# A graph transformer layer on one core: the prologue rebuilt around batches of four graphs

**Profiler page.** The page is one execution under the profiler, slowest core; times in us unless marked ns, Lnnn a source line. Parts: engine busy times, 40 slices in busy tenths (PEclk is TensorE's granted clock), DMA queues, the critical chain, the costliest instruction groups (busy, mean ns, idle before and its releaser), DMA issues.

```text
span 3101.4 us, 47269 instructions
## 1 busy us (share of the span) xinstructions
PE 2431.1 (78%) x15289; PEld 1757.3 (57%) x15289; DVE 1837.9 (59%) x3753; ACT 1018.2 (33%) x1946; POOL 1923.6 (62%) x1945
## 2 busy tenths in 40 slices
PE   3642389898999898963678787979797979797967
PEld 1110378777777777752456565656465656565644
DVE  1778423333333333326787878787878787878743
ACT  1322111111111111112145454545363636353535
POOL 1330477777777777735766676767676767677702
PEclk9665599999999999986789898989898989898989
DMA  5323344444444444436755555555546464655400
GB/s 128 100 72 123 100 120 120 120 120 119 119 119 120 124 119 119 120 118 208 227 152 161 154 160 160 154 164 148 171 140 183 128 182 135 180 144 178 136 15 8
DMA packets 177396, 416.40 MB, mean 134 GB/s; under 512 B 34148, under 2 KB 86492, under 8 KB 176862
## 3 DMA queue, kind: packets, MB, share of 16 engines
q0 software_dynamic: 105792, 315.51, 35.1%
q1 hardware_dynamic: 60556, 78.30, 8.1%
q10 hardware_dynamic: 10946, 21.49, 2.5%
HBM read 382.28 MB, written 34.11 MB: 134 GB/s over the span
## 4 chain that ended last, share of the span: by engine, by line
PE 33%; DVE 11%; issue 5%; ACT 2%; DMA 1%; POOL 1%; DVEq 0%; ACTq 0%; POOLq 0%
PE banks L1789 22%; PE banks L1773 9%; DVE kv_rows L1598 2%; PE banks L1761 2%; DVE score_raw L1631 2%; DMA kv_rows<-kv_table,kv_stage 1%; DVE prod L1624 1%; DVE x_tile L1742 1%; POOL kv_rows L1479 1%; DVE wide L1688 1%; ACT parts L1566 1%; ACT wide L1565 1%; DVE st L1660 0%; PE banks L1811 0%; DVE wide L1713 0%
## 5 line engine op out<-in xcount | busy, mean ns | idle before, releaser
L1479 POOL DMA_INDIRECT kv_rows<-kv_table,kv_stage x800 | 852.6, 1066 | 295.7 <-issue 211.7
L688 POOL DMA_INDIRECT rows<-hn_table,src_stage x800 | 760.0, 950 | 356.1 <-issue 240.3
L807 PE MATMUL banks<-w_parts,agg 128*125 128x384 f16 x4320 | 757.1, 333 | 0.0
L807 PEld LDWEIGHTS banks<-w_parts,agg 128*125 128x125 f16 x4320 | 587.3, 140 | 110.8
L1773 PE MATMUL banks<-kv_rows,hot_node 128*125 128x264 f32 x1600 | 443.9, 425 | 125.8 <-DVE kv_rows L1598 116.4
L745 DVE TENSOR_TENSOR agg<-banks,agg 128x450 f16<-128x450 f32 x200 | 125.3, 627 | 588.5 <-ACT agg L705 588.5
L1773 PEld LDWEIGHTS banks<-kv_rows,hot_node 128*125 128x125 f32 x1600 | 319.0, 207 | 210.2 <-issue 143.4
L1498 POOL TENSOR_TENSOR parts<-wide,parts 128x500 f16<-128x500 f32 x200 | 243.2, 1227 | 301.7 <-ACT parts L1566 301.0
L705 ACT ACTIVATE agg<-banks 128x450 f16<-128x450 f32 x200 | 111.9, 559 | 722.1 <-PE banks L793 718.0
L1565 ACT ACTIVATE wide<-banks,bn_bias,bn_scale 128x500 f32<-128x500 f32 x320 | 245.1, 766 | 231.7 <-PE banks L1789 227.3
L793 PE MATMUL banks<-hot,rows 128*128 128x108 f16 (+2 forms) x3200 | 216.7, 223 | 110.0 <-DMA rows<-hn_table,src_stage 99.3
(11 more groups left out here) (210 smaller groups left out, 2348.2 us busy)
## 6 DMA issues: line engine op xcount, KB each, us to landing
loc_rows<-node_in_window SPq DMA_DIRECT2D x40, 640.0 KB, 5.8
rows<-hn_table,src_stage POOLq DMA_INDIRECT x800, 3.7
kv_rows<-kv_table,kv_stage POOLq DMA_INDIRECT x800, 3.8
kv_table<-kvo SPq DMA_DIRECT2D x40, 250.0 KB
relation_weights<-res ACTq DMA_DIRECT2D x12, 576.0 KB
bases<-relation_weights ACTq DMA_DIRECT2D x9, 768.0 KB, 9.5
x_in<-in_x SPq DMA_DIRECT2D x20, 250.0 KB
hn_table<-hl SPq DMA_DIRECT2D x20, 250.0 KB
```

Of the source, the lines that this page charges most:

```text
L688: p.indirect_dma_start(out=rows[b % RING][:, k, :], out_offset=None, in_=t["tab"], in_offset=bass.IndirectOffsetOnAxis(ap=stage[q][:, col: ...
L807: m = e.matmul(cps[g % 2][h][0:GN, 0:HC], agg[g % 2][:, pa, kc, r, :], w[:, r, kc, pw, h * HC:(h + 1) * HC], start=(first == 0), stop=(fir ...
L1479: p.indirect_dma_start(out=kv[b % RK][:, k, :], out_offset=None, in_=t["kv"], in_offset=bass.IndirectOffsetOnAxis(ap=stage[h][:, col:col + ...
```

**Starting point.**

- time, median of 3 runs (lowest, highest): 3101.28 us (3101.14 to 3115.52)
- the profiled execution: own time, span: 3102.97 us, 3101.4 us
- PE, DVE, ACT, POOL busy: 78%, 59%, 33%, 62%
- first 360 us: PE, DVE, ACT, POOL busy: 150.76, 224.07, 87.16, 74.45 us
- first gather of the convolution issued: at 341.60 us
- weight product, 72x72 by 72x512: 66.9 us in all, for 48 products

**Task.**

```python
def graph_norm(x, w, b, ms):                      # B = 40 graphs
    xr = x.reshape(B, N // B, D)
    mean = xr.mean(axis=1, keepdims=True)
    sub = xr - mean * ms
    std = jnp.sqrt((sub ** 2).mean(axis=1, keepdims=True) + 1e-06)
    return (w * sub / std + b).reshape(N, D)

def rel_graph_conv(h, src, dst, etype, bases, comb, bias):
    W = jnp.einsum('rb,bio->rio', comb, bases)
    hW = jnp.einsum('nd,rde->rne', h, W)
    msg = hW[etype, src]
    out = jax.ops.segment_sum(msg, dst, num_segments=N) + bias
    return jax.nn.relu(out)

hn = graph_norm(_layernorm(x), gn1_w, gn1_b, gn1_ms)   # the prologue makes hn and W
Q, K, V = (rel_graph_conv(hn, src, dst, etype, ...) for q, k, v)
```

**Patch.** The nodes go in 10 batches of four graphs. POOL loads x and applies the row norm; TensorE turns the rows so that a feature lies on a partition, VectorE takes the graph's statistics along the turned rows, ScalarE applies scale and shift to them, and TensorE turns them back. Weights are stored and read back through the sync queue, in nine pieces (three relations of Q, K or V). The window starts come from 125 list heads spread by a product, and each window's edges are gathered by six indexed transfers straight into a tile. Lines that were removed stand in the listing above; the core of what was added:

```diff
+class Steps:
+    def __init__(self, sem, names):
+        self.sem, self.names = sem, names
+    def at(self, s, name):
+        return s * len(self.names) + self.names.index(name) + 2
+    def before(self, s):
+        return s * len(self.names) + 1
...
+    LONG = ED // GN
+    PG = 4
+    NBT = NG // PG
+    XR = 3
+    WR = 3
+    CHUNKS = [(0,), (1, 2), (3,), (4, 5), (6,), (7, 8), (9,), (10,), (11,)]
...
+        win = early(HB, 9 * LONG, 6 * ROWS, I32).rearrange("p (h a e) -> p h a e", h=2, a=3)
+        wst = sb("weights_back", [128, WR, 3 * KC, D], F32)
+        y = sb("y", [GN, 2, PG, D], F32)
+        nT = sb("normed", [128, 2, KC, PG * GN], F32)
+        DA = Steps(sem("row_norm_steps"), ["stats", "moments", "rinv", "shift"])
+        DB = Steps(sem("graph_norm_steps"), ["stats", "moments", "a", "b", "c", "d", "e", "f", "g", "h"])
+        AB = Steps(sem("graph_apply_steps"), ["std", "apply"])
...
+        yT = lambda k: ps[4 + k // PG][:, (k % PG) * GN:(k % PG + 1) * GN]
+        nT_of = lambda b, k: nT[:, b, k // PG, (k % PG) * GN:(k % PG + 1) * GN]
+        rowsb = t["psum"][0:GN, 6:8, :].rearrange("p b (g d) -> p (b g) d", g=2)
+        single = edges.rearrange("a (e o) -> (a e) o", o=1)
...
             @block.sync
             def _(sp):
                 for k in range(2):
+                    sp.dma_start(dl[:, k, :], dst[k:k + ED].rearrange("(p e) -> p e", p=GN)).then_inc(dloaded, 16)
                 for k, n in enumerate(("gn1_ms", "gn1_w", "gn1_b")):
+                    sp.dma_start(lines[:, k, :], a[n].rearrange("(k p) -> k p", p=128)).then_inc(lp, 16)
+                def store_weights(k):
+                    sp.wait_ge(copied, 4 * (k + 1))
+                    e, cc = k // 4, k % 4
+                    sp.dma_start(t["wdr"].rearrange("r (i c) o -> (r i) c o", i=S)[:, cc * 8:(cc + 1) * 8, e * D:(e + 1) * D],
+                                 res[:, k % 2].rearrange("p a (c o) -> p (a c) o", c=2)).then_inc(stw[k % 2], 16)
+                def load_back(n):
+                    e, q = n // 3, n % 3
+                    for k in range(2):
+                        sp.wait_ge(stw[k], 16 * 2 * (e + 1))
+                    if n >= WR:
+                        sp.wait_ge(wlo, n - WR + 1)
+                    sp.dma_start(wst[:, n % WR], t["wdr"][3 * q:3 * q + 3, :, e * D:(e + 1) * D]
+                                 .rearrange("r (k p) o -> p (r k) o", p=128)).then_inc(lw[n % WR], 16)
+                for i in range(NBT + 3):
+                    if has(i - 2):
+                        sp.wait_ge(low, i - 1)
+                        sp.dma_start(tg[:, i - 2], hl[:, i % 2]).then_inc(st[i % 2], 16)
+                    if i < len(CHUNKS):
+                        for k in CHUNKS[i]:
+                            store_weights(k)
+                    if i == 6:
+                        sp.wait_ge(edge, 7)
+                        sp.dma_start(t["lrow"].rearrange("(h p e) -> p h e", h=2, e=WIN), lrow[:]).then_inc(rel_out, 16)
+                    for n in {3: (0, 1, 2), 7: (3, 4), 9: (5,), 10: (6, 7), 12: (8,)}.get(i, ()):
+                        load_back(n)
...
 
             @block.gpsimd
             def _(p):
+                for b in range(XR):
+                    p.dma_start(x[:, b], xg[:, b]).then_inc(lx[b], 16)
...
+                p.wait_ge(row_ready, 1)
+                for h in range(2):
+                    p.indirect_dma_start(out=rows[:, h, :], out_offset=None, in_=dst[0:ED].rearrange("(t e) -> t e", e=LONG),
+                                         in_offset=bass.IndirectOffsetOnAxis(ap=rowi[:, h:h + 1], axis=0)).then_inc(rload, 16)
+                for i in range(NBT):
+                    if i == 2:
+                        p.wait_ge(start_ready, 1)
+                        for h in range(2):
+                            for r in range(3):
+                                p.indirect_dma_start(out=win[:, h, r, :], out_offset=None, in_=single,
+                                                     in_offset=bass.IndirectOffsetOnAxis(ap=starti[:, h:h + 1], axis=0),
+                                                     element_offset=r * EP
+                                                     ).then_inc(wload, 16)
+                    p.wait_ge(DA.sem, DA.at(i, "shift"))
+                    if i >= 2:
+                        p.wait_ge(y_turned, i - 1)
+                    for g in range(PG):
+                        m = p.tensor_scalar(y[:, i % 2, g, :], x[:, i % XR, g, :], rinv[:, i % 2, g:g + 1], nmr[:, i % 2, g:g + 1],
+                                            ALU.mult, ALU.add)
+                    m.then_inc(y_ready, 1)
+                    if has(i + XR):
+                        p.wait_ge(y_ready, i + 1)
+                        p.dma_start(x[:, i % XR], xg[:, i + XR]).then_inc(lx[i % XR], 16)
...
+                s.wait_ge(lx[0], 16)
+                for h in range(2):
                     load_bases(h)
+                def convert(n):
+                    e, q = n // 3, n % 3
+                    s.wait_ge(lw[n % WR], 16 * (n // WR + 1))
+                    s.activation(w[:, 3 * q:3 * q + 3, :, 0, e * D:(e + 1) * D],
+                                 wst[:, n % WR].rearrange("p (r k) o -> p r k o", k=KC), ACT.Copy, scale=SW).then_inc(whi, 1)
+                for i in range(NBT + 2):
                     if has(i):
+                        s.wait_ge(DA.sem, DA.at(i, "moments"))
+                        s.activation(rstd[:], mv[:, :, 1], ACT.Sqrt, bias=eps[0:GN, 0:1]).then_inc(rdev, 1)
                     if has(i - 2):
+                        s.wait_ge(back, i - 1)
+                        if i >= 4:
+                            s.wait_ge(st[i % 2], 16 * (i // 2 - 1))
+                        s.activation(hl[:, i % 2, :, 0, :], rowsb, ACT.Copy).then_inc(high, 1)
+                    if i == 1:
+                        load_bases(2)
+                    if has(i - 1):
+                        j = i - 1
+                        s.wait_ge(DB.sem, DB.at(j, "d"))
+                        s.activation(gs[:, 3, :], gs[:, 2, :], ACT.Sqrt, bias=eps[:, 1:2]).then_inc(AB.sem, 1)
+                        s.wait_ge(DB.sem, DB.at(j, "h"))
+                        if j >= 2:
+                            s.wait_ge(back, j - 1)
+                        for k in range(KC * PG):
+                            m = s.activation(nT_of(j % 2, k), yT(k), ACT.Identity, bias=ab[:, j % 2, 1, k:k + 1],
+                                             scale=ab[:, j % 2, 0, k:k + 1])
+                        m.then_inc(AB.sem, 1)
+                    if i < len(CHUNKS):
+                        for k in CHUNKS[i]:
+                            for m in range(4 * k, 4 * k + 4):
+                                weights(m)
+                    for n in {5: (0, 1), 7: (2,), 8: (3, 4), 10: (5,)}.get(i, ()):
+                        convert(n)
+                for n in (6, 7, 8):
+                    convert(n)
 
...
+                def bounds():
+                    v.wait_ge(dloaded, 32)
+                    v.tensor_copy(firstf[:], dl[:, 0, 0:1]).then_inc(first_ready, 1)
+                    v.wait_ge(pool, 3)
+                    v.tensor_copy(bound[:], boundi[:]).then_inc(first_ready, 1)
+                    v.wait_ge(first_ready, 2)
+                    v.tensor_scalar(diag[:], t["ident"][0:GN, 0:GN], firstf[:], None, ALU.mult).then_inc(first_ready, 1)
+                    v.wait_ge(spread, 1)
+                    for h in range(2):
+                        i = v.tensor_scalar(junk[:, h, 0:GN], ps[0][0:HB, 0:GN], bound[:, h:h + 1], 0.0, ALU.is_lt, ALU.add,
+                                            accum_out=cnt[:, h:h + 1])
+                    i.then_inc(first_ready, 1)
+                    v.wait_ge(first_ready, 4)
+                    v.tensor_scalar(rowf[:], cnt[:], -1.0, 0.0, ALU.add, ALU.max)
+                    v.tensor_scalar(rowi[:], cnt[:], -1.0, 0.0, ALU.add, ALU.max).then_inc(row_ready, 1)
...
+                def starts():
+                    v.wait_ge(rload, 32)
+                    v.tensor_copy(rowsf, rows).then_inc(edge, 1)
+                    v.wait_ge(edge, 1)
+                    for h in range(2):
+                        i = v.tensor_scalar(junk[:, h, :], rowsf[:, h, :], bound[:, h:h + 1], 0.0, ALU.is_lt, ALU.add,
+                                            accum_out=cnt2[:, h:h + 1])
+                    i.then_inc(edge, 1)
+                    v.wait_ge(edge, 2)
+                    v.scalar_tensor_tensor(starti[:], rowf[:], float(LONG), cnt2[:], ALU.mult, ALU.add).then_inc(start_ready, 1)
...
+                def windows():
+                    v.wait_ge(wload, 16 * 6)
+                    v.tensor_copy(winf, win).then_inc(bad_ready, 1)
...
+                def columns(n):
+                    h, r = n // 3, n % 3
+                    v.wait_ge(turned, n + 1)
+                    name = {DST: "loc", SRC: "src", TYP: "key"}[r]
```

(259 more changed lines are left out.)

326 lines of the change are left out of this document (106 added, 220 removed).

**Effect.** Change in run time: -3.8%.

| | before | after |
|---|---|---|
| time, median (lowest to highest), 4 runs each | 3101.21 us (3096.92 to 3115.52) | 2985.13 us (2980.99 to 2987.81) |
| ratio, 95% interval | | 0.9624 [0.9608, 0.964] |
| profiled span | 3101.4 us | 2982.9 us |
| first row statistics on VectorE | 58.0 us | 20.1 us |
| last low part of the normed rows done | 302.2 us | 198.3 us |

The flag comes 127.2 us earlier: 37.9 us of it lie ahead of the first statistics, 66.0 us in the batches (244.2 to 178.2 us) and 23.3 us between the last rows and the flag (37.1 to 13.8 us). What follows the first gather is 8.8 us longer.

The account below looks back on a forecast made before the run. The prediction took the prologue to be bound by its start, then VectorE. After the change, 26 + 127 + 23 + 20 + 15 us make a prologue of 211 us instead of 340, saving about 129: 2972 us, range 2932 to 3022.

Parts of the forecast that it names:

- VectorE bounds the batches before the change: Prologue before, after its start: VectorE is the bound, busy 19.2 of 20 us in a late stretch.
- The forecast's count of VectorE's work: Prologue before: reciprocal 3.35 us, six passes of 0.69 us, statistics and row norm about 1.9 us; 9.4 us a batch, 188 us for twenty.
- The list of row heads delays the start: Start of the prologue before: VectorE waits 32.9 us for the strided list; TensorE is busy 11.5 of the first 50 us.
- The sum of the prologue after: Start of the kernel after up to the flag: all terms together 211 us instead of 340 us, saving about 129 us.
- First products done: Start of the prologue after: first products done at 26 us, since the strided list is gone.
- Steps with eight products: Batches of the prologue after: a step takes 19 us with eight weight products, 14 us with four; eight such steps 127 us.
- Last three steps: Late in the prologue after: the last three steps through the engines take 23 us.
- Weights back, converted and flag: End of the prologue after: last weights read back and converted, and flag written, 20 us.
- the 15 us set aside for waits not seen: Prologue after: a term of 15 us in the sum for waits the forecast could not see.
- The feared case of 27 us a step: Prologue after, rival: serial round, twelve steps 324 us plus start, time about 3115 us; no separate chance given, slower 0.03.
- The round through the engines bounds after the change: Batches of the prologue after: VectorE, with about 8.5 us per four graphs, no longer bounds; the round does.
- Nothing behind the prologue changes: From the convolution's gathers on: nothing changes, so every microsecond cut from the prologue should leave the total.

**Why the time came out near the forecast although its reading of the kernel before was wrong.**

The forecast was 2972 us, between 2932 and 3022; the kernel after took 2985.1 us.

**The main cause.** The prologue, which everything else waits for, ends 127.2 us earlier: 37.9 us at its start, 66.0 us in its batches and 23.3 us at its end. In the batches two bounds lay one under the other. The upper one was the sync queue: it fetched the starts of five windows, issued five copies, and only then came to the next row load, 12.3 us a batch. With the copies left out the kernel before fell from 3105.6 to 3056.8 us. With the copies kept and only the row loads moved to POOL's queue, batches in the middle took 9.2 us too, so it was the row load's place in the queue, and not the bytes of the copies, that set the beat. The lower one was VectorE at 9.2 us: with its wide reciprocal cut too, the kernel without copies fell by another 52.2 us to 3004.6 us, where the reciprocal cut alone had given only 5.9 us. The change removes both: six indexed gathers replace the 200 copies, and the reciprocal runs over 128x8 instead of 125x512. The gains at the start and at the end are read from the two traces; no run undoes either alone. At the end, converting, turning and counting the windows' tiles took VectorE from 321.6 us to the flag at 339.3 us, and now stands between the batches.

**"VectorE bounds the batches before the change": wrong.** This step was read from a late stretch (260 to 280 us), where VectorE was busy 19.2 of 20 us; by then the last row load had been issued, at 259.5 us, and no batch waited for one any more. In the middle of the prologue (180 to 220 us) it was busy 29.3 of 40 us. The forecast's count of VectorE's work was good, 9.4 us a batch and 188 us for twenty (9.2 us measured where nothing waits), but the batches took 244.2 us. The row that fills the gap stood in the same profile: the first operation of a batch waited 57.5 us for x in all. With the reciprocal alone taken away, that wait grew to 104.3 us and the batch kept its 12 us. The wrong reading did no harm to the number, because the forecast took the old prologue's length as measured and added up only the new one; that the change also took the copies off the sync queue, without which its cut of VectorE's work would have gained little, was luck as far as the forecast goes.

**"The list of row heads delays the start": right, but only part of it.** VectorE's wait for the first list went from 32.9 to 17.1 us, 15.8 us less. Another 22.2 us came off between that wait and the first statistics (25.1 to 2.9 us): a product and two passes over 125 list heads take the place of a broadcast and four passes over 665, and the counting over the gathered rows (whose wait was 13.0 us before) and the constants now come behind the statistics of the first batches.

**The sum of the prologue after: 211 us forecast, 212.1 us measured, by errors that cancel.** First products done, after which the first rows are turned: 26 us forecast, 34.4 us measured, since the products waited until 27.5 us for their first operand from memory. A step handles one batch of four graphs with four or eight weight products. Steps with eight products: 19 us each forecast, 20.8, 21.7 and 22.3 us measured; with four: 14 forecast, 14.7 to 14.9 measured; together 138.6 against 127 us. Last three steps: 23 against 25.3 us. Weights back, converted and flag: 20 against 13.8 us. The first terms together ran 22.3 us over; the 15 us set aside for waits not seen and the 6.2 us spared at the end covered 21.2 of them. That the reserve had just this size is luck. The feared case of 27 us a step didn't come: no step took more than 22.3 us.

**"The round through the engines bounds after the change": right.** In the kernel after, the timeline of TensorE and that of ScalarE over a step with four products:

```profile
58.19 1.88 PE L609 MATMUL banks<-bases,kron 72*72 72x512 f32 x4
66.32 3.69 PE L609 MATMUL banks<-bases,kron 72*72 72x512 f32 x4 [6.25 <-ACT res L358]
69.80 1.85 PE L640 MATMUL banks<-ident,y 125*128 125x125 f32 x8
```

```profile
59.21 1.00 ACT L381 ACTIVATE hl<-banks 125x1024 f16<-125x1024 f32 x1
60.33 0.30 ACT L387 ACTIVATE gs<-gs,eps 128x8 f32<-128x8 f32 x1
62.94 2.88 ACT L392 ACTIVATE normed<-banks,scale_shift 128x125 f32<-128x125 f32 x8 [2.30 <-DVE scale_shift L581]
65.67 1.08 ACT L358 ACTIVATE res<-banks 72x512 f32<-72x512 f32 x2
```

TensorE runs two products, fills both banks, and stands 6.25 us until ScalarE, which goes through the square root and the scaling first, comes to empty them. ScalarE in turn waited 2.30 us for VectorE's scale and shift before it could scale the rows. With 67 us of reciprocals put back on VectorE in this kernel the time grew by 17.6 us. That ScalarE's turn in the round costs TensorE these waits is read from the trace; no run shortened it. The batches of the kernel after take 178.2 us in all; the old ones, freed of copies and reciprocals, took 139.0 us (63.2 to 202.2 us). Against that stripped form, whose whole time was 3004.6 us, the new batches are slower by 39 us; they also carry the windows' tiles, which the old form does at its end, and how much of the 39 us this is wasn't measured.

**"Nothing behind the prologue changes": off by 8.8 us.** Of the 13 us by which the gain fell short (116 us measured, 129 forecast) this is the larger part. From the first gather to the end it took 2759.8 us before and 2768.6 us after; the attention stage alone got 11.6 us longer (1686.5 to 1698.1 us), and what lies ahead of it 2.8 us shorter. With the removed tables declared again the stage still took 1694.1 us, so their absence doesn't explain it. The code behind the prologue is the same; the cause was not found.

The Trainium skill, "DMA: Bandwidth & Descriptors", section "Issuing engines are not separate DMA queues", says that starting transfers from several engines only saves the sequencer's time for initiating them, which is usually small beside the transfer. Here it wasn't small: initiating five copies of 6 KB with their starts took 11.3 us of the 12.3 us of a batch, while one such copy landed 2.2 us after its issue (median of POOL's hundred). The same page of the Trainium skill, section "Latency and other measured facts", gives about 600 ns as the floor of a tensor load; of the hundred on the sync queue here the shortest took 261 ns and the median 276 ns, below that floor (the longest took 2683 ns).

**What to carry to other kernels.**

A queue that issues many small transfers with starts read into its registers can set the beat as an engine can: lay its issues out in time and compare its beat with that of the engines before calling one of them the bound. Where a busy engine also waits for a load again and again, cut its work only together with what delays the load, since each alone gave 6 and 49 us here and both 101 us. A stretch near the end of a stage, where the side work has run out, doesn't stand for the stage.

**What was not expected of the hardware.**

Fetching five window starts into the sync queue's registers took longer (6.2 us) than issuing the five copies that used them (5.1 us); in that batch the first of the five reads alone took 2.47 us. One load of 500 KB of rows issued by POOL took 1.4 us to issue, the sync queue's load of 250 KB 0.28 us. And the attention stage took 5 to 12 us longer in every kernel with the new prologue, although its code is unchanged; neither the cause nor a remedy was found.
